# First expert row of batches 1 to 3 weighted on ScalarE and added on GpSimd ahead of the last layer, with new orders for that layer

**Profile.** One profiled execution on the slowest core, in us unless ns is written; L12 is line 12 of the kernel. 1 busy time (PEld: TensorE's weight loads), 2 busy tenths in 40 slices (PEclk: granted clock), 3 DMA queues, 4 the chain that ended last, 5 costly groups with the idle time before them and its releaser, 6 DMA issues.

```text
span 217.7 us, 4339 instructions
## 1 busy us (share of the span) xinstructions
PE 174.2 (80%) x1218; PEld 157.6 (72%) x1218; DVE 153.0 (70%) x604; ACT 104.2 (48%) x271; POOL 115.2 (53%) x135
## 2 busy tenths in 40 slices
PE   2992966696239995999999999998899697788850
PEld 2881965596228985999999999998787376685640
DVE  1875599858754683678887777787139989899531
ACT  3477619223123551555567787775003653654420
POOL 1449974777777775378854354454401034335520
PEclk9998596555557998899999999999999979999997
DMA  6999000111144443312222222201153300001013
GB/s 170 332 398 350 38 3 26 49 50 46 33 120 101 101 109 80 81 49 64 68 73 65 67 63 63 62 29 36 39 183 106 96 0 5 0 0 51 0 48 96
DMA packets 16462, 18.24 MB, mean 84 GB/s; under 512 B 2443, under 2 KB 13963, under 8 KB 16424
## 3 DMA queue, kind: packets, MB, share of 16 engines
q1 hardware_dynamic: 14168, 13.28, 21.5%
q0 software_dynamic: 2272, 4.69, 6.4%
HBM read 12.23 MB, written 6.73 MB: 87 GB/s over the span
## 4 chain that ended last, share of the span: by engine, by line
PE 46%; DVE 23%; DMA 9%; SPq 8%; issue 6%; ACT 4%; POOL 1%; DVEq 0%
PE bank L746 11%; PE bank L737 5%; PE bank L729 5%; PE bank L731 5%; PE bank L730 5%; DMA yb<-y_rows 3%; DVE stats L1059 3%; PE bank L645 3%; SPq L414 2%; DVE xg L1300 2%; SPq L431 2%; ACT pr L895 2%; PE bank L595 2%; DVE x L1330 2%; DVE xk L1347 2%
## 5 line engine op out<-in xcount | busy, mean ns | idle before, releaser
L522 POOL DMA_INDIRECT y_rows<-ys,dst_row x39 | 37.6, 964 | 34.0 <-DVE ys L1253 31.2
L506 POOL DMA_INDIRECT slots<-xr,pos x32 | 31.3, 980 | 13.2 <-issue 8.4
L467 POOL TENSOR_TENSOR rstd<-ve,power 128x4 f32<-128x4 f32 x16 | 17.3, 1079 | 34.0 <-DVE ve L1068 33.8
L746 PE MATMUL bank<-down_sb,hid_t 128*128 (+1 forms) x234 | 33.3, 279 | 1.3 <-ACT hid_t L953 1.3
L746 PEld LDWEIGHTS bank<-down_sb,hid_t 128*128 128x128 f32 (+1 forms) x234 | 29.9, 195 | 2.5 <-issue 1.8
L729 PE MATMUL bank<-up_hi,rows_hi 128*128 x78 | 29.7, 380 | 1.3 <-DVE rows_lo L1246 1.0
L953 ACT ACTIVATE hid_t<-bank 128x384 f32<-128x384 f32 x39 | 19.2, 492 | 17.1 <-PE bank L737 17.1
L1253 DVE COPY ys<-bank 128x128 f32<-128x128 f32 x39 | 11.4, 292 | 21.3 <-PE bank L746 21.3
L949 ACT ACTIVATE xk<-bank 128x352 f32<-128x352 f32 x39 | 18.1, 464 | 16.7 <-PE bank L731 15.2
L731 PE MATMUL bank<-up_hi,rows_lo 128*128 x78 | 26.0, 334 | 0.0
L730 PE MATMUL bank<-up_sb,rows_hi 128*128 x78 | 26.0, 333 | 0.0
(11 more groups left out here) (178 smaller groups left out, 376.6 us busy)
## 6 DMA issues: line engine op xcount, KB each, us to landing
up_sb<-in_up_t SPq DMA_DIRECT2D x4, 704.0 KB, 9.0
xb<-slots SPq DMA_DIRECT2D x39, 65.0 KB, 1.9
yb<-y_rows SPq DMA_DIRECT2D x3, 512.0 KB, 3.8
xg<-in_x SPq DMA_DIRECT2D x4, 256.0 KB, 4.8
down_sb<-in_down_t SPq DMA_DIRECT2D x1, 1024.0 KB, 12.9
out_rows<-xh SPq DMA_DIRECT2D x4, 256.0 KB, 2.3
y_rows<-ys,dst_row POOLq DMA_INDIRECT x39, 2.2
slots<-in_spare_rows SPq DMA_DIRECT2D x8, 65.0 KB
```

The source lines that it names most:

```text
L467: return nc.gpsimd.tensor_tensor(out, ve[n][:, row], power[:], ALU.pow).then_inc(s[signal], 1)
L506: pool.indirect_dma_start(out=slots_dram, out_offset=bass.IndirectOffsetOnAxis(ap=pos[:, n, at:at + 1], axis=0), in_=xr[n][:, t, :], in_of ...
L522: pool.indirect_dma_start(out=y_dram, out_offset=bass.IndirectOffsetOnAxis(ap=dst_row[:, b:b + 1], axis=0), in_=ys[b % RING][:], in_offset ...
L746: last = mm(ht_bank[par][:, HP:HP + D], hid_t[par][0:kk, c * P:(c + 1) * P], down_sb[0:kk, c, bass.ds(e, 1), :].rearrange("p o c -> p (o c)"),
```

**Timings so far.**

- time, median of 3 executions: 219.33 us (216.85 to 222.33)
- the profiled execution: its time, its span: 219.48 us, 217.7 us
- busy over the span: PE 80%, VectorE (DVE) 70%, ScalarE (ACT) 48%, GpSimd (POOL) 53%
- busy from 164 to 170 us: PE 5.57, DVE 5.73, ACT 1.80, POOL 1.08 of 6 us
- busy from 178 to 186 us: PE 6.12, DVE 7.41, ACT 4.40, POOL 3.08 of 8 us
- busy from 202 to 210 us: PE 6.28, DVE 4.08, ACT 3.62, POOL 2.52 of 8 us
- batch 0 in ScalarE: `xt` from 164.50 us, ReLU of the projection from 166.31 us

**Computes.**

```python
# x: (4, 512, 128) f32; ctx_1024: (4, 77, 128)
x = x + _L0_xattn_ref(ctx_1024, ctx_1024, _layernorm(x), L0_xattn_wi, mask)
x = x + _L0_ffn_ref(_layernorm(x), ...)     # ends in: sum_k(yk * c[..., None]) + skip
x = x + _L1_xattn_ref(_layernorm(x), ctx_1024, mask_BxS2_if1, L1_xattn_W, L1_xattn_diagonal)
x = x + _L1_ffn_ref(_layernorm(x), L1_ffn_W_r, L1_ffn_W_k, L1_ffn_W_v, L1_ffn_mu_r, L1_ffn_mu_k)

# _L1_xattn_ref
x1_rep = relu(x1 @ W.T);  x2_rep = relu(x2 @ W.T)
alpha  = softmax((x1_rep * diagonal) @ x2_rep.T + m);  return alpha @ x2
# _L1_ffn_ref
xr = mu_r * x + (1 - mu_r) * x_prev;  xk = mu_k * x + (1 - mu_k) * x_prev
return sigmoid(xr @ W_r.T) * (relu(xk @ W_k.T) ** 2 @ W_v.T)
```

**Patch.** For batches 1 to 3, ScalarE multiplies the first expert row by its weight in place in `yb` (stage `y0`), GpSimd adds it to `skip` (stage `s0`), and VectorE does only the four instructions of the second row, onto `skip`, after waiting for GpSimd. Batch 0 is combined as it was. The loads keep their conditions. All places in `BACK` are new; with the new stages, those of the first part are:

```diff
-    combine=(3.0, 6.8, 9.2, 12.9),
-    stats=(5.4, 15.4, 16.9, 22.6),
-    t_xh=(5.5, 9.3, 12.6, 18.1),
-    xt=(6.4, 10.2, 14.7, 19.0),
+    combine=(3.0, 9.5, 12.3, 21.2),
+    stats=(5.4, 13.5, 15.0, 25.0),
+    y0=(5.5, 7.5, 10.9),
+    t_xh=(5.5, 11.0, 14.9, 23.0),
+    xt=(6.8, 12.1, 15.8, 23.9),
...
-    relu=(8.6, 12.8, 17.0, 21.5),
-    scores=(10.0, 16.8, 23.1, 31.3),
-    max=(11.5, 18.4, 25.1, 32.5),
-    exp=(13.4, 20.0, 27.1, 34.0),
+    s0=(8.1, 9.3, 12.3),
+    relu=(9.0, 14.3, 19.9, 27.1),
+    scores=(9.8, 15.8, 21.7, 28.7),
+    max=(10.9, 17.0, 23.6, 30.1),
+    exp=(12.7, 18.6, 25.2, 31.7),
...
-    res=(19.9, 26.7, 33.9, 39.5),
+    res=(18.4, 27.5, 32.7, 38.0),
...
-    gate=(36.7, 46.6, 51.2, 53.3),
+    gate=(40.6, 44.9, 50.5, 52.7),
```

```diff
+            def add_y0(i):
+                n = i + 1
+                pool.wait_ge(s["c_y0"], n)
+                nc.gpsimd.tensor_tensor(skip[n][:], skip[n][:], yb[n % 2][:, :, 0, :], ALU.add).then_inc(s["c_s0"], 1)
...
+            def c_scale_y0(i):
+                n = i + 1
+                if i == 0:
+                    act.wait_ge(s["weight_done"], 1)
+                act.wait_ge(yb_in[n], 16)
+                for t in range(G):
+                    last = nc.scalar.activation(yb[n % 2][:, t, 0, :], yb[n % 2][:, t, 0, :], ACT.Copy,
+                                                scale=weight[:, 0, n * G + t:n * G + t + 1])
+                last.then_inc(s["c_y0"], 1)
...
                 dve.wait_ge(yb_head if n == 0 else yb_in[n], 16)
-                for k, onto in ((0, skip), (1, xg)):
-                    if k:
-                        dve.wait_ge(s["c_step"], n + 1)
+                if n:
+                    dve.wait_ge(s["c_s0"], n)
+                for k, onto in ((0, skip), (1, xg)) if n == 0 else ((1, skip),):
+                    if k and n == 0:
+                        dve.wait_ge(s["c_step"], 1)
```

More of the change, by code:

```diff
@@ L108 @@
 BACK = dict(
-    combine=(3.0, 6.8, 9.2, 12.9),
-    stats=(5.4, 15.4, 16.9, 22.6),
-    t_xh=(5.5, 9.3, 12.6, 18.1),
-    xt=(6.4, 10.2, 14.7, 19.0),
-    rstd3=(7.0, 17.1, 18.6, 24.2),
-    rt=(7.2, 11.3, 15.6, 20.0),
-    relu=(8.6, 12.8, 17.0, 21.5),
-    scores=(10.0, 16.8, 23.1, 31.3),
-    max=(11.5, 18.4, 25.1, 32.5),
-    exp=(13.4, 20.0, 27.1, 34.0),
[L119 to L122, removed]
-    res=(19.9, 26.7, 33.9, 39.5),
[L124 to L135, removed]
-    gate=(36.7, 46.6, 51.2, 53.3),
-    add=(38.3, 47.8, 52.1, 54.1),
+    combine=(3.0, 9.5, 12.3, 21.2),
[3 more added lines that the diff above has]
+    xt=(6.8, 12.1, 15.8, 23.9),
+    rstd3=(7.0, 15.2, 16.7, 26.6),
+    rt=(7.5, 12.9, 18.4, 25.6),
+    s0=(8.1, 9.3, 12.3),
[3 more added lines that the diff above has]
+    exp=(12.7, 18.6, 25.2, 31.7),
+    t_pr=(14.2, 20.1, 26.9, 33.3),
+    pt=(15.1, 21.0, 27.8, 34.2),
+    recip=(16.5, 21.0, 27.3, 33.8),
+    pv=(17.1, 24.4, 31.4, 36.1),
+    res=(18.4, 27.5, 32.7, 38.0),
+    stats4=(19.6, 28.7, 34.0, 39.1),
+    rstd4=(21.2, 30.3, 35.6, 40.8),
+    z=(22.5, 31.6, 36.9, 42.1),
+    t_z=(23.7, 32.6, 39.5, 44.4),
+    zt=(24.6, 33.5, 40.4, 45.3),
+    dz=(25.4, 34.3, 42.9, 46.1),
+    mix=(26.6, 35.5, 44.2, 47.3),
+    k=(27.6, 40.2, 45.1, 48.2),
+    sq=(28.9, 41.4, 46.3, 49.5),
+    kv=(30.3, 43.3, 49.3, 51.4),
+    r=(34.0, 37.4, 41.2, 46.1),
+    tanh=(36.3, 39.6, 43.5, 48.4),
+    gate=(40.6, 44.9, 50.5, 52.7),
+    add=(41.9, 47.1, 51.4, 53.4),
 )
@@ L322, in build @@
             b_xt_mm b_xt b_lo b_up b_th b_gs b_hid b_ht_mm b_ht b_dn b_y b_dst
-            c_step c_x2 c_ve c_rstd c_xt_mm c_xt c_rt_mm c_rt c_sc c_sm c_max c_exp c_rinv
+            c_step c_y0 c_s0 c_x2 c_ve c_rstd c_xt_mm c_xt c_rt_mm c_rt c_sc c_sm c_max c_exp c_rinv
             c_pt_mm c_pt c_pv c_x3 c_ve4 c_rstd4 c_z c_zt_mm c_zt c_dz c_xk c_k c_r c_rk c_ka
@@ L379, in back @@
         def back(*stages):
-            return in_order([(BACK[name][n], n, f) for name, f in stages for n in range(B)])
+            return in_order([(when, n, f) for name, f in stages for n, when in enumerate(BACK[name])])
         tr_turn = {use: i for i, use in enumerate(in_order(front((("t_x", "x"), ("t_x1", "x1")))))}
@@ L552, in add_mix @@
                 nc.gpsimd.tensor_tensor(xh[n][:], xh[n][:], x1[n][:], ALU.add).then_inc(s["c_res"], 1)
-            for stage, n in back(("rstd3", rstd3), ("rstd4", rstd4), ("dz", before), ("add", add_mix)):
+            for stage, n in back(("s0", add_y0), ("rstd3", rstd3), ("rstd4", rstd4), ("dz", before), ("add", add_mix)):
                 stage(n)
@@ L1005, in c_tanh @@
                                      ).then_inc(s["c_tg"], 1)
-            for stage, n in back(("xt", c_move_xt), ("relu", c_relu_rt), ("exp", c_exp), ("pt", c_move_pt),
+            for stage, n in back(("y0", c_scale_y0), ("xt", c_move_xt), ("relu", c_relu_rt), ("exp", c_exp), ("pt", c_move_pt),
                                  ("zt", c_move_zt), ("tanh", c_tanh), ("sq", c_relu_k)):
```

**After the run.** Slower: a run takes 1.5% more time than it did.

The changed kernel takes 221.27 us (median of 4 executions, 220.66 to 223.66) against 218.33 us for the kernel before, executed beside it: a ratio of 1.0149, 95% interval 1.0084 to 1.0214, so about 1.5% slower. (This chip shows a faster and a slower state, and the ratios here are of fast executions alone, so they differ a little from the quotient of the medians.) Its profiled execution took 221.81 us, with a span of 220.0 us.

What follows compares the result with a forecast made beforehand. VectorE was taken to bound the kernel after the first combination (busy 7.53 of 8 us). New idle time of 6.5 us less 4.2 us removed loses 2.3 us; 0.7 us returns: about +1.6 us, 221.0 us, range 218.3 to 223.6 us.

Steps and rivals of the forecast that it cites:

- About +1.6 us, 221.0 us: Whole kernel: 2.3 us lost before 179 us, perhaps 0.7 us taken back later, giving 221.0 us.
- The loop of GpSimd, combination, load and ScalarE: Path feeding VectorE: GpSimd's addition delays batch 1's combination about 1.3 us, then batch 3's load, its weighting and batch 0's exponentials.
- 4.2 us taken from VectorE: VectorE's combinations: four instructions of 347 ns removed for three batches, 12 x 0.347 = 4.2 us.
- 6.5 us of new idle time before 179 us: VectorE before 179 us: new waits of about 6.5 us, outweighing the 4.2 us of work removed.
- 2.3 us lost: VectorE before 179 us: 6.5 us of new idle time outweighs 4.2 us removed, a loss of 2.3 us.
- The first residual near 179.5 us: Batch 0's residual, after its exponentials: near 179.5 us instead of 178.3, with batch 3 still uncombined.
- The later part takes back 0.7 us: Later, looser part of the schedule: takes back perhaps 0.7 us of the 2.3 us lost.
- The waits cost only 1.5 us, and the time ends near 217.0 us: Strongest opposing case: early loads or other batches' work for VectorE keep waits to 1.5 us; near 217.0 us, no chance given.

**Why the prediction was right, and where its sum was not.**

The main cause of the measured 1.5% (221.27 us against 218.33) is that ScalarE, which runs its stages in order, was made to wait for reloaded rows ahead of the first batch's own stages. With nothing but the weighting of batches 2 and 3 (and GpSimd's addition for batch 3) moved behind those stages, the kernel took 217.80 us, 0.9947 of the kernel before (0.9891 to 1.0004), and the stretch from the start of the first combination to the end of the last VectorE instruction fell from 54.53 to 49.52 us (51.70 in the kernel before). With the order kept but the rows loaded early into four buffers, it fell to 51.33 us (219.35 us, ratio 1.0029). A second, smaller loss stands at the end: GpSimd's new order held up VectorE's normalization of batch 3, 1.4 us. Stretches are of one profiled execution of each kernel; "after 7.4 us" and the like count from the start of the first combination, 161.32 us before and 160.82 us with the change.

Point by point:

- **"About +1.6 us, 221.0 us."** Measured 221.27 us. Against the kernel executed beside it that is +2.9 us, and the stretch grew by 2.8 us: the direction was right, the forecast growth about half. That the figure in us came out closer than the sum is luck: the kernel before measured 1 us less in that comparison (218.33) than in the times that the prediction started from (219.33).
- **The loop of GpSimd, combination, load and ScalarE: right, nearly to the tenth.** GpSimd's addition delays batch 1's combination, that the load of batch 3, and that the weighting which stands ahead of batch 0's exponentials. Batch 0's ReLU was predicted after 7.6 us and came after 7.4 (168.21 us); its exponentials were predicted after 13.2 and came after 13.07 us. The weighting of batch 3 began when its rows landed, predicted at about 172.5 us, measured at 172.2. One weighting took 1.28 us (1.4 predicted), one addition 1.26 us (1.0 predicted).
- **"4.2 us taken from VectorE": too large.** The rows of the combination shrank by 3.5 us. Twelve instructions times their mean of 347 ns count overlaps twice: four in a row take 1.14 us of VectorE's time, not 1.39. The group's busy time, or a timeline's row, is the price; the mean of one is not.
- **"6.5 us of new idle time before 179 us": 6.8 us measured** (4.3 us for scores, 2.5 us for GpSimd's addition).
- **"2.3 us lost" by then, as idle time less work removed: near the measurement by luck.** With the measured terms the same subtraction gives 6.8 - 3.5 = 3.3 us, and the lag at the first residual was 2.45 us (19.45 instead of 17.00). Up to a fixed place the two orders have not done the same work: batch 3 was still uncombined there, where before it was done.
- **"The first residual near 179.5 us": too early.** It was predicted 18.2 us after the first combination and came after 19.45. From the exponentials to the residual 5.0 us were given, and it took 6.38, at a granted TensorE clock of 0.75 on average; with the weighting moved, at 1.00, it took 5.50. So 0.9 us of the miss go with the clock, and 5.0 us was too short even at the full one.
- **"The later part takes back 0.7 us": true up to the last statistics (those of batch 3, ahead of its normalization), and there the step failed.** The lag fell from 2.45 to 1.7 us, near the predicted sum. Behind the last statistics it grew by 1.2 us, for which the prediction had no term. The new order put GpSimd's addition of the first output (202.90 to 204.17 us) and a token difference on top of VectorE's normalization of batch 3, on the path to the end: 2.79 us instead of 1.11. Before, that addition had held up the normalization of batch 2 (2.06 us), ahead of the last statistics. With these two GpSimd stages moved alone, the normalization of batch 3 took 1.12 us, the time from the last statistics to the end 12.28 us instead of 13.68, and the stretch 53.39 us (220.36 us, ratio 1.0101).
- **"The waits cost only 1.5 us, and the time ends near 217.0 us"**, the strongest way to the other side: it needed rows that land early or other work for VectorE, and the order given had neither. Both faults mended at once made it so: 215.84 us, ratio 0.9869 (0.9817 to 0.9922), with all 3.8 us of weighting on ScalarE and all 3.8 us of addition on GpSimd in place. So the added work is not what costs.

The stretch adds up: 51.70 us before; 48.16 us with the change and both faults mended (3.5 us less); 1.4 us more with GpSimd's end as changed (49.52); 5.0 us more with the weighting where the change put it (54.53). That the 3.5 us come from the 3.5 us taken off VectorE is not shown. 1.6 of them lie between batch 0's exponentials and its residual (7.08 us before, 5.50 with both faults mended), where the granted TensorE clock averaged 0.76 before and 1.00 then; other places in the orders changed as well, and no run separates these.

**What to carry to other kernels.**

Work moved to an engine with spare time joins that engine's order, and if it waits for a load, everything behind it waits too: put it behind the stages that feed the bottleneck, and look up when its data land, and what starts that load, before choosing its place. When a combination also frees the buffer for the next load, delaying its end delays the next batch's rows: batch 1's ended 7.6 us after the first began instead of 6.1, and batch 3's rows landed 11.4 us after it instead of 10.0. And a busy share of 48% says nothing about whether an engine is free at the moment that matters.

**What the runs showed of the hardware.**

- VectorE and GpSimd hold each other up. The four normalizing instructions (one SBUF input, SBUF output) took 1.11 us alone and 2.79 us when GpSimd's addition and difference ran. The first of them took 1.28 us and ended at 204.25 us, just behind the addition (202.90 to 204.17); the second took 1.07 us beside the difference (204.13 to 205.16); the last two took 0.33 us each. A combination with two SBUF inputs took 2.21 us instead of 1.14, and the token mixing 1.75 us instead of 0.75. With the GpSimd stages moved away from it, the normalization took 1.12 us again. The Trainium skill, page "SBUF — State Buffer", section "SBUF: two separate sides", says that the port pair which the two engines share is an exclusive lock, held for the whole instruction, and that the loser blocks fully; the trace agrees (the first instruction was blocked until the 1.27 us addition had ended, the second through the difference).
- The same stage takes longer at a lower granted TensorE clock, and a wait of TensorE stood ahead of most such stretches. In the changed kernel, after TensorE had waited 3.65 us (170.4 to 174.0 us), the clock averaged 0.75 from 173.89 to 180.27 us, between its levels of 1.2 and 2.4 GHz; in the kernel before, after 2.12 us, it averaged 0.76 from 171.24 to 178.32 us; where the weighting stood later and the wait was 0.69 us, it was 1.00 in the same stage. With the order of the changed kernel up to there and only GpSimd's end moved, it averaged 0.63, and the stage took 7.07 us instead of 6.38. One wait alone does not decide it: with both faults mended, waits of 1.29 and 0.77 us were followed by an average of 0.54 (179.68 to 183.34 us), and with the weighting moved alone the like waits, 1.29 and 0.78 us, by 1.00. No run varied the wait by itself.
- Four ScalarE copies of 128x128 f32 in place, with a scale for each partition, took 1.28 us; GpSimd's addition of 128x512 f32 took 1.26 us, against 1.04 us for its difference within one buffer.
